# Split store semaphores, gates between taps, and an earlier logarithm and ramp in a fused state-space, attention and expert block

## The chip, the cores and the metric

One core of a Trainium2 chip runs the whole kernel. The metric is the device time of one execution in microseconds (us). TensorE (PE in the profile) multiplies matrices, VectorE (DVE), ScalarE (ACT) and GpSimd (POOL) work on elements, SyncE (SP) issues the transfers (DMA). Each engine runs its own list of instructions in order; semaphores alone order the engines among each other.

## The reference

16 images of 192 channels and 32 x 32 positions pass three residual parts:

```python
x = x + conv_ssm(group_norm(x))       # in_proj, 3x3 depthwise conv, silu, chunked scan, norm, gate by z, out_proj
t = tokens(x)                         # (16, 1024, 192)
t = t + attention(layer_norm(t))      # 6 heads, causal
t = t + experts(layer_norm(t))        # 4 experts, top 2 of a softmax, gelu, 192 -> 768 -> 192
x = from_tokens(t)

# the chunked scan: 8 chunks of 128 tokens, 12 heads, state 32
dt    = softplus(zxbcdt[..., dt columns] + dt_bias)
dA_cs = cumsum(dt * A)                                    # within a chunk
att   = (C @ B.T) * exp(dA_cs[i] - dA_cs[j]) * dt[j]      # j <= i
y     = att @ x + exp(dA_cs) * C @ prev_state             # prev_state carried from chunk to chunk
```

All arithmetic is float32 in effect: weights and activations of most products are split into a high and a low part, hence five matmuls for one product.

## The kernel before

**Stages.** The images run one after the other. `front(it)` is one pass: input projection, convolution, chunk loop, attention and the gates of image `it`, and woven into it the experts of image `it - 1`. Pass 0 has no experts, passes 1 to 14 are a hardware loop on each engine, pass 15 stands behind it, and a tail runs the experts of image 15 alone.

**Experts.** Per image there are 2 halves of 4 experts (8 blocks), each of 6 units. `up(u)` (five matmuls into `h_ps`) is followed by ScalarE's `gelu(u)` (`h_raw`, `h_hi`), POOL's `low_halves` (`h_lo`) and `down(u)` (five matmuls into `y_ps`). After the last downs of a block (`finish`), VectorE's `add_outputs(k)` weights the block's result with the gates and adds it to `acc`; behind blocks 3 and 7 half 0 and half 1 of `acc` are stored (`store`, L417 ff.). A block's first down waits for the add_outputs of the block before (`y_added`).

**The turn between images.** At the end of a pass the gate logits come from 24 small matmuls (bank 2). Then TensorE transposes the token sums `t2` into four banks (`t2t`: two halves, two parts each, banks 3, 0, 1, 2), and ScalarE's `start_sum(n)` copies a half into `acc`, once `out_sent` says that all four transfers of the stores before are done. VectorE does the low part of the next image's input (`gn_low`), add_outputs(7), then the gates (L850 to L873), waiting once for ScalarE's Exp (L1166). The next pass begins with the projections `("proj", m, n)`, 7 tiles of two halves, banks in turn 0, 1, 2, each freed by the reader of the fill before.

**The head of a pass.** Tiles 0 to 3 go through ScalarE (`projected(m)`) into `x_pad`; tiles 4 to 6 are `z`. VectorE convolves each of tiles 0 to 3 in nine taps (L672, L674). Before the taps it runs `spread_gates`: it waits for the gates that TensorE transposed (`gates_across`) and spreads them into `gates_t`. Units 0 to 11 lie between the projections. The time steps `dt` take three VectorE steps (`time_steps(1)` to `(3)`), one behind each of tiles 1 to 3, with a ScalarE Exp and Ln between them. ScalarE's order is silu(0), silu(1), `z` copies, Ln, silu(2), silu(3); each change of function loads a table (ACT_TABLE_LOAD).

**Chunk loop.** For chunk c TensorE does the transposes `xt`, the sums `decay` and `c4`, the exponents `d` from a POOL `ramp` (two affine_selects; one buffer, which lies in the memory of `h_raw`, `h_hi` and `h_lo`), `cb`, and then y(c-1). ScalarE turns `d` into `att` only once y(c-1) has read the old one. Each bank's fills and their readers stand in a table (`psum_plan`), whose order TensorE follows; `drained_act` and `drained_dve` count the reads.

## Time and profile before

| | us |
|---|---|
| median of 3 runs (6761.22 to 6771.68) | 6768.06 |
| profiled execution, its own time | 6768.96 |
| its span, first to last instruction | 6767.2 |
| PE busy | 5864.0 (87%) |
| DVE busy | 4115.9 (61%) |
| ACT busy | 3531.4 (52%) |
| POOL busy | 1580.9 (23%) |

The mean granted TensorE clock is 0.921 of full speed; it takes one of two levels, 1.2 GHz (0.50) and 2.4 GHz (1.00). A timeline merges equal instructions that follow each other (x12 is twelve of them); in brackets stands how long the engine was idle before and what released it. L12 is line 12 of the kernel. The chain of waits is the work that ended last, followed back from the end. A window's row gives the busy time within a stretch.

### The profile page before, as it was taken

To read this page: it belongs to the slowest core of one execution; us is meant where nothing else is said; L and a number is where in the kernel's file an instruction comes from. 1 tells how busy PE (TensorE), PEld (TensorE's weight loads), DVE (VectorE), ACT (ScalarE), POOL (GpSimd) and SP (SyncE) were. 2 spreads that over 40 slices of the span, in tenths; PEclk is the share of its full clock that TensorE was granted. 3 is DMA by queue.
4 is the path that set the end of the run, shared out by engine and by line. 5 is a ranking of instruction groups with operands and counts; after the bars stand their busy time and mean duration, and the time that the engine had idled before them with its cause. 6 is when DMAs were issued, how large, how long until landed. Compare 5 with 4: busy or idle time off the path is not lost.

```text
span 6767.2 us, 104381 instructions
## 1 busy us (share of the span) xinstructions
PE 5864.0 (87%) x33488; PEld 4049.7 (60%) x33488; DVE 4115.9 (61%) x8089; ACT 3531.4 (52%) x6226; POOL 1580.9 (23%) x1252
## 2 busy tenths in 40 slices
PE   4788989889898898988889898898988989889899
PEld 3456556665656666566565666655656565666656
DVE  6556575655666656565665756557565566655652
ACT  2335555555555555545555455555555555555554
POOL 1013131221312213131231312213122131321314
PEclk9779989899898998989989899998989989899999
DMA  1000000000000000000000000000000000000000
GB/s 55 5 8 8 9 8 3 11 8 11 6 3 11 8 11 6 3 11 8 11 6 11 4 8 11 8 9 8 3 11 8 11 6 3 11 8 11 6 3 8
DMA packets 24078, 61.24 MB, mean 9 GB/s; under 512 B 5074, under 2 KB 5972, under 8 KB 23508
## 3 DMA queue, kind: packets, MB, share of 16 engines
q1 hardware_dynamic: 23508, 54.02, 2.8%
q8 instruction: 312, 5.11, 0.3%
q14 instruction: 258, 2.11, 0.1%
HBM read 41.42 MB, written 12.58 MB: 8 GB/s over the span
## 4 chain that ended last, share of the span: by engine, by line
PE 61%; DVE 16%; issue 10%; ACT 9%; POOL 1%; DMA 1%; ACTq 0%; SPq 0%; DVEq 0%; POOLq 0%
PE h_ps L1192 10%; PE front_ps L1192 8%; PE front_ps L1459 6%; DVE xs L674 6%; PE front_ps L1267 4%; PE front_ps L1443 4%; PE h_ps L1430 3%; PE front_ps L1472 3%; PE front_ps L1348 3%; PE front_ps L1351 2%; PE front_ps L1389 2%; PE y_ps L1225 2%; PE y_ps L1229 2%; PE y_ps L1230 2%; PE y_ps L1226 2%
## 5 line engine op out<-in xcount | busy, mean ns | idle before, releaser
L898 POOL TENSOR_TENSOR h_lo<-h_raw,h_hi 128x512 fp32r<-128x512 f32 x768 | 1084.7, 1417 | 4160.4 <-ACT h_hi L978 4160.3
L1192 PE MATMUL h_ps<-ffn_in,w 128*128 128x512 f32 x3840 | 1083.7, 416 | 87.6 <-ACT h_hi L978 51.1
L977 ACT ACTIVATE h_raw<-h_ps,b 128x512 f32<-128x512 f32 x768 | 529.3, 689 | 939.0 <-PE y_ps L1230 616.1
L1192 PEld LDWEIGHTS h_ps<-ffn_in,w 128*128 128x128 f32 x3840 | 724.8, 197 | 288.1 <-ACT h_hi L978 79.7
L997 ACT ACTIVATE probs<-front_ps 128x512 f32<-128x512 f32 (+3 forms) x1152 | 506.7, 489 | 566.8 <-PE front_ps L1446 378.1
L785 DVE TENSOR_REDUCE mx<-h_ps 128x1 f32<-128x512 f32 (+1 forms) x960 | 493.5, 553 | 416.8 <-PE h_ps L1430 260.3
L674 DVE SCALAR_TENSOR_TENSOR xs<-x_pad,conv_w,xs 128x1024 f32<-128x1024 f32 (+1 forms) x512 | 724.3, 1415 | 18.2
L978 ACT ACTIVATE h_hi<-h_ps,b 128x512 fp32r<-128x512 f32 x768 | 524.6, 683 | 0.0
L1459 PE MATMUL front_ps<-probs,ones 128*32 128x512 f32 (+3 forms) x2304 | 506.1, 518 | 0.0
L1459 PE MATMUL front_ps<-probs,v_tok 128*32 128x512 f32 (+3 forms) x2304 | 506.0, 518 | 0.0
L1443 PEld LDWEIGHTS front_ps<-q_t,k_t 98*128 98x128 f32 x1152 | 218.6, 198 | 418.1 <-ACT probs L997 251.3
L1443 PE MATMUL front_ps<-q_t,k_t 98*128 98x512 f32 (+3 forms) x1152 | 435.8, 433 | 21.2 <-ACT probs L997 21.2
L1192 PE MATMUL front_ps<-x_hat,w_in 128*128 128x512 f32 x1120 | 336.9, 458 | 81.9 <-ACT acc L997 59.3
L1225 PE MATMUL y_ps<-h_hi,w 128*128 128x512 f32 x768 | 315.6, 411 | 101.8 <-DVE acc L505 101.8
L1430 PE MATMUL h_ps<-k_t,q_t 96*128 96x512 f32 (+1 forms) x960 | 336.1, 413 | 44.2 <-DVE k_t L778 28.7
L977 ACT ACT_TABLE_LOAD x181 | 232.2, 1283 | 212.6 <-PE h_ps L1192 211.6
L1192 PEld LDWEIGHTS front_ps<-x_hat,w_in 128*128 128x128 f32 x1120 | 249.2, 227 | 154.5 <-ACT acc L997 60.0
L1229 PE MATMUL y_ps<-h_lo,w 128*128 128x512 f32 x768 | 316.6, 412 | 21.6 <-POOL h_lo L898 20.8
L497 DVE SCALAR_TENSOR_TENSOR y_ps<-y_ps,b,gate_rows 128x512 f32<-128x512 f32 x256 | 181.4, 755 | 207.9 <-PE y_ps L1230 205.8
L1226 PE MATMUL y_ps<-h_hi,w 128*128 128x512 f32 x768 | 307.2, 400 | 0.0
L1227 PE MATMUL y_ps<-h_hi,w 128*128 128x512 f32 x768 | 306.9, 400 | 0.0
L1230 PE MATMUL y_ps<-h_lo,w 128*128 128x512 f32 x768 | 304.4, 396 | 0.0
(245 smaller groups left out, 11516.0 us busy)
## 6 DMA issues: line engine op xcount, KB each, us to landing
x_raw<-x_dram SPq DMA_DIRECT2D x16, 512.0 KB, 4.0
x_raw<-x_dram SPq DMA_DIRECT2D x32, 256.0 KB, 5.1
x_res<-x_dram SPq DMA_DIRECT2D x16, 512.0 KB, 3.9
out_dram<-acc SPq DMA_DIRECT2D x32, 256.0 KB, 2.0
group_mean<-group_mean_dram SPq DMA_DIRECT2D x16, 256.0 KB, 6.3
x_res<-x_dram SPq DMA_DIRECT2D x16, 256.0 KB, 4.6
out_dram<-acc SPq DMA_DIRECT2D x32, 128.0 KB, 2.3
w_raw<-w_dram SPq DMA_DIRECT2D x4, 768.0 KB, 4.7
```

The source lines that it names most:

```text
L674: last = v.scalar_tensor_tensor(conv_sum, win, w, conv_sum, ALU.mult, ALU.add)
L785: v.reduce_max(mx[:, k:k + 1], bank(("max", h, k))[:, 0:n], AXX).then_inc(S["drained_dve"], 1)
L898: p.tensor_tensor(h_lo[:, u % 2, :], h_raw[:, u % 2, :], h_hi[:, u % 2, :].bitcast(F32), ALU.subtract).then_inc(S["h_lo_ready"], 1)
L977: s.activation(h_raw[:, u % 2, :], up_ps(u), ACT.Gelu, bias=b1[:, col:col + 1])
L978: s.activation(h_hi[:, u % 2, :], up_ps(u), ACT.Gelu, bias=b1[:, col:col + 1]).then_inc(S["h_hi_ready"], 1)
L997: s.activation(dst, src, func, **kw).then_inc(S["drained_act"], 1)
L1192: last = mm(dst, l, r, start=start and i == 0, stop=stop and i == 4)
L1225: mm(y, w[:, 0:P], h_hi[:, h, :], start=ht == 0, stop=False)
L1229: mm(y, w[:, 0:P], h_lo[:, h, :], start=False, stop=ht == HT - 1)
L1430: last = mm(ps[:, 0:n], q_t[0:3 * AD, h % 2, tok(t)], k_t[0:3 * AD, h % 2, c0:c0 + n], start=True, stop=not diagonal)
L1443: last = mm(ps[:, 0:n], k_t[0:3 * AD + 2, h % 2, tok(t)], q_t[0:3 * AD + 2, h % 2, c0:c0 + n], start=True, stop=not diagonal)
L1459: last = mm(o[r:r + AD, :], w, probs[:, k % 4, 0:n], start=k < 3, stop=k in (4, 10, 11), skip_group_check=True)
```

## The change

- `out_sent` becomes `out_sent_0` and `out_sent_1`, one for each half's two transfers. The four `t2t` fills go to banks 0 to 3 in order and get a drain count of their own (`drained_sum`). ScalarE runs `start_sum(it, 0)` at the end of the pass ahead of the gates' Exp, and `start_sum(it - 1, 1)` in the next pass behind `projected(0)` (after the loop for the last image).
- VectorE runs add_outputs(7) behind the first four gate steps. TensorE runs `gates_across` behind units 0 to 2, into bank 3; `spread_gates` stands behind tap 3 of tile 0.
- ScalarE runs Ln ahead of silu(0); then silu(0) to silu(2), two `z` tiles, silu(3), the last `z` tile. On VectorE `time_steps(3)` and add_outputs(1) stand between the taps 2, 3 and 4 of tile 3.
- POOL makes the first `da_rep` and ramp before it waits for `xt` of chunk 0 and clears `state_bd`. TensorE's `d` of chunk 1 stands behind y(0), in the bank table too.

```diff
@@ psum_plan
-            for g in range(G):
+            for g in range(G if c != 1 else 0):
                 add(("d", c, g), (3, 6, 7)[g], "act")
             add(("cb", c), 4, "dve")
         if c > 0:
             add(("y", c - 1), 2, "dve")
+        for g in range(G if c == 1 else 0):
+            add(("d", c, g), (3, 6, 7)[g], "act")
...
-            add(("t2t", n, b), (3, 0, 1, 2)[2 * n + b], "act")
+            add(("t2t", n, b), 2 * n + b, "sum")
...
+        gates_ps = front_ps[0:32, 3, 256:256 + P]
@@ sync
                 sp.dma_start(out[bass.ds(nx - 1, 1), 0:P, half(n)].rearrange("a c t -> (a c) t"),
-                             acc[:, 0, half(n)]).then_inc(S["out_sent"], 16)
+                             acc[:, 0, half(n)]).then_inc(S[f"out_sent_{n}"], 16)
@@ vector
-                if experts:
-                    spread_gates(it)
                 dve.wait_ge(S["pad_zero"], at(it, "pad_zero", 1))
                 for m in range(CONV_TILES):
...
                         if t < 8:
                             link(last)
+                        if experts and (m, t) == (0, 3):
+                            spread_gates(it)
+                        if (m, t) == (3, 2):
+                            time_steps(3)
+                        if experts and (m, t) == (3, 3):
+                            add_outputs(it, 1)
                     last.then_inc(S["conv_done"], 1)
-                    if m > 0:
+                    if 0 < m < 3:
                         time_steps(m)
                     if experts and m == 1:
                         add_outputs(it, 0)
-
-                if experts:
-                    add_outputs(it, 1)
...
                 if more:
                     gn_low(it + 1)
-                if experts:
-                    add_outputs(it, 7)
-
-
                 dve.wait_ge(S["filled"], full(it, ("gate",)))
...
                 v.tensor_tensor(lgt, lgt, col.unsqueeze(2).to_broadcast([P, CH, EXPERTS]), ALU.subtract).then_inc(S["gate_in"], 1)
+                if experts:
+                    add_outputs(it, 7)
                 dve.wait_ge(S["gate_exp"], at(it, "gate_exp", 1))
@@ gpsimd
-                pool.wait_ge(S["filled"], full(it, ("xt", 0))).then_inc(passed, 1)
-                p.memset(state_bd[:], 0.0).then_inc(S["sbd_ready"], 1)
                 pool.wait_ge(S["da_ready"], at(it, "da_ready", 1)).then_inc(passed, 1)
                 pool.wait_ge(S["da_split"], at(it, "da_split", 1)).then_inc(passed, 1)
                 repeat_da(0)
                 if experts:
                     pool.wait_ge(S["h_used"], prev(it, "h_used", 2 * HT)).then_inc(passed, 1)
                 make_ramp(0)
+                pool.wait_ge(S["filled"], full(it, ("xt", 0))).then_inc(passed, 1)
+                p.memset(state_bd[:], 0.0).then_inc(S["sbd_ready"], 1)
                 repeat_da(1)
@@ scalar
+            def start_sum(it, n):
+
+                act.wait_ge(S[f"out_sent_{n}"], at(it, f"out_sent_{n}", 0))
+                for b in range(2):
+                    act.wait_ge(S["filled"], full(it, ("t2t", n, b)))
+                    scale = {} if b == 0 else {"scale": strict[:, REST - 1:REST]}
+                    s.activation(acc[:, b, half(n)], bank(("t2t", n, b)), ACT.Copy, **scale).then_inc(S["drained_sum"], 1)
...
                 projected(0)
+                if experts:
+                    start_sum(it - 1, 1)
                 for u in first[:3]:
...
+                act.wait_ge(S["dt_one"], at(it, "dt_one", 1))
+                s.activation(dt_tmp[:, 3], dt_tmp[:, 2], ACT.Ln).then_inc(S["dt_log"], 1)
                 silu(0)
                 silu(1)
-                for m in range(4, CONV_TILES + G):
-                    projected(m)
-                act.wait_ge(S["dt_one"], at(it, "dt_one", 1))
-                s.activation(dt_tmp[:, 3], dt_tmp[:, 2], ACT.Ln).then_inc(S["dt_log"], 1)
                 silu(2)
+                projected(4)
+                projected(5)
                 silu(3)
+                projected(6)
...
+                start_sum(it, 0)
                 act.wait_ge(S["gate_in"], at(it, "gate_in", 1))
                 s.activation(gt[:, 1], gt[:, 0], ACT.Exp).then_inc(S["gate_exp"], 1)
-                start_sum(0)
-                start_sum(1)
@@ tensor
             def gates_across(nx):
                 pe.wait_ge(S["gates_ready"], prev(nx, "gates_ready", 1))
-                pe.wait_ge(S["drained_act"], prev(nx, "drained_act", RANK[("t2t", HALVES - 1, 1)] + 1))
-                nc.tensor.transpose(front_ps[0:32, 2, 0:P], gates[:].rearrange("p c e -> p (c e)"), ident[:]).then_inc(S["gt_filled"], 1)
+                pe.wait_ge(S["drained_sum"], prev(nx, "drained_sum", RANK[("t2t", HALVES - 1, 1)] + 1))
+                nc.tensor.transpose(gates_ps, gates[:].rearrange("p c e -> p (c e)"), ident[:]).then_inc(S["gt_filled"], 1)
...
                     if experts:
-                        if m == 0:
-                            gates_across(it)
                         if m == 2:
                             finish(it, 0)
                         if m == 4:
                             finish(it, 1)
                         for u in range(3 * m, 3 * m + 3 if m < 4 else 0):
                             unit(it, u)
+                        if m == 0:
+                            gates_across(it)
...
-                        pe.wait_ge(S["ramp_ready"], at(it, "ramp_ready", 2 * (c + 1)))
...
+                        if c != 1:
+                            exponent_sums(c)
...
                         last.then_inc(S["filled"], 1)
+                        if c == 1:
+                            exponent_sums(c)
```

`exponent_sums(c)` is the removed code (the wait for the ramp, then six matmuls into three banks) under a name.

## Rows read from the trace of the kernel before

**Rows 1.** Chain of waits over the whole run: start us, us, what; two of its stores
```profile
2101.70 3.41 DMA out_dram<-acc
...
2514.20 3.41 DMA out_dram<-acc
```

**Rows 2.** Timeline, turn between images: start us, us, engine, line, operation [idle before <-releaser]
```profile
2509.53 2.42 PE L1267 MATMUL front_ps<-ident,x 128*128 128x128 f32 x12
...
2509.93 1.42 DVE L497 SCALAR_TENSOR_TENSOR y_ps<-y_ps,b,gate_rows 128x512 f32<-128x512 f32 x2
...
2512.70 0.68 DVE L509 TENSOR_TENSOR acc<-acc 64x512 f32<-64x512 f32 x1
...
2513.88 1.11 PE L1267 MATMUL front_ps<-ident,x 128*128 128x128 f32 x4 [1.93 <-DVE gt L851]
...
2514.08 0.19 DVE L854 TENSOR_TENSOR gt<-gt,ln_t 128x32 f32<-128x32 f32 x1
...
2517.70 0.60 ACT L997 ACTIVATE acc<-front_ps 128x512 f32<-128x512 f32 x1 [3.17 <-DMA out_dram<-acc]
...
2518.93 4.64 PE L1192 MATMUL front_ps<-x_hat,w_in 128*128 128x512 f32 x10 [3.94 <-ACT acc L997]
```

**Rows 3.** Timeline, gates and first units of the new image
```profile
2523.82 0.28 DVE L516 CAST gates_t<-front_ps 32x128 fp32r<-32x128 f32 x1 [5.99 <-PE front_ps L1250]
...
2525.28 0.74 DVE L672 TENSOR_SCALAR xs<-x_pad,conv_w 128x1024 f32<-128x1024 f32 x1
...
2526.97 0.68 ACT L978 ACTIVATE h_hi<-h_ps,b 128x512 fp32r<-128x512 f32 x1
...
2527.70 1.43 PE L1192 MATMUL h_ps<-ffn_in,w 128*128 128x512 f32 x5 [1.64 <-ACT h_hi L978]
...
2530.20 0.39 PE L1230 MATMUL y_ps<-h_lo,w 128*128 128x512 f32 x1
```

**Rows 4.** Stretches, TensorE alone: us from:to, length, busy (instructions), granted clock, DMA
```profile
2551.60:2558.70 7.10, 0.09 (x1) 0.70 0.00 0
...
2582.90:2586.00 3.10, 0.02 (x1) 0.85 0.00 0
```

**Rows 5.** Timeline, last convolution tile and the logarithm
```profile
2574.19 7.18 DVE L674 SCALAR_TENSOR_TENSOR xs<-x_pad,conv_w,xs 128x512 f32<-128x512 f32 x8
...
2576.22 2.20 ACT L1032 ACTIVATE xs<-xs,conv_b 128x1024 f32<-128x1024 f32 x2
...
2577.90 0.39 PE L1230 MATMUL y_ps<-h_lo,w 128*128 128x512 f32 x1
...
2583.57 1.28 ACT L1061 ACT_TABLE_LOAD   x1
...
2585.18 0.26 DVE L654 TENSOR_TENSOR dt_t<-dt_t,x 128x96 f32<-128x96 f32 x1 [3.82 <-ACT x L1061]
```

**Rows 6.** Timeline, first chunks
```profile
2590.24 1.57 POOL L922 TENSOR_SCALAR_AFFINE_SELECT ramp<-da_hi 128x1536 fp32r<-128x1536 f32 x1
...
2599.80 0.73 PE L1334 MATMUL front_ps<-ramp,strict_r 128*128 128x512 f32 x2
...
2601.40 0.48 PE L1339 MATMUL h_ps<-x,xs 32*128 32x128 f32 x2
...
2604.30 0.55 PE L1267 MATMUL front_ps<-ident,xs 128*128 128x128 f32 x3
...
2606.04 0.73 PE L1334 MATMUL front_ps<-ramp,strict_r 128*128 128x512 f32 x2
...
2610.49 0.35 PE L1355 MATMUL front_ps<-x_w,x 128*32 128x96 f32 x8
```

**Rows 7.** Chain of waits, VectorE's taps: start us, us, what
```profile
2527.38 1.29 DVE xs L674
...
2530.93 2.21 DVE xs L674
...
2539.22 0.76 DVE xs L672
```

More of the change, by code:

```diff
@@ L137 @@
 NF = len(FILLS)
-ORDER = {who: [n for n, f in FILLS.items() if f[2] == who] for who in ("act", "dve")}
+ORDER = {who: [n for n, f in FILLS.items() if f[2] == who] for who in ("act", "dve", "sum")}
 RANK = {n: i for who in ORDER for i, n in enumerate(ORDER[who])}
@@ L289, in bank @@
             return front_ps[:, b] if b < 4 else h_ps[:, b - 4] if b < 6 else y_ps[:, b - 6]
-        PER = {"filled": NF, "drained_act": len(ORDER["act"]), "drained_dve": len(ORDER["dve"]),
-               "dve_step": DVE_STEPS, "act_step": 0, "x_in": 48, "xres_in": 32, "out_sent": 64,
+        PER = {"filled": NF, "drained_act": len(ORDER["act"]), "drained_dve": len(ORDER["dve"]), "drained_sum": len(ORDER["sum"]),
+               "dve_step": DVE_STEPS, "act_step": 0, "x_in": 48, "xres_in": 32, "out_sent_0": 32, "out_sent_1": 32,
                "gn_stats": 1, "gn_sq": 1, "gn_filled": 2, "gn_read": 2, "gn_root": 1, "xn_ready": 1, "xhi_ready": 1, "xhat_ready": 1,
@@ L394, in _ @@
                     sp.dma_start(w_raw[:, k % 2, :, 0:n], src).then_inc(raw_in[k % 2], 16)
-            sp.sem_inc(S["out_sent"], 64)
+            sp.sem_inc(S["out_sent_0"], 32)
+            sp.sem_inc(S["out_sent_1"], 32)
             def load_image(i):
@@ L420, in store @@
                 sp.dma_start(out[bass.ds(nx - 1, 1), 0:P, half(n)].rearrange("a c t -> (a c) t"),
-                             acc[:, 0, half(n)]).then_inc(S["out_sent"], 16)
+                             acc[:, 0, half(n)]).then_inc(S[f"out_sent_{n}"], 16)
                 sp.dma_start(out[bass.ds(nx - 1, 1), P:C_MODEL, half(n)].rearrange("a c t -> (a c) t"),
-                             acc[P - REST:P, 1, half(n)]).then_inc(S["out_sent"], 16)
+                             acc[P - REST:P, 1, half(n)]).then_inc(S[f"out_sent_{n}"], 16)
             sp.wait_ge(prepared, 1)
@@ L442, in _ @@
             store(images, 1)
-            sp.wait_ge(S["out_sent"], 64 * (images + 1))
+            sp.wait_ge(S["out_sent_0"], 32 * (images + 1))
+            sp.wait_ge(S["out_sent_1"], 32 * (images + 1))
         @block.vector
@@ L512, in spread_gates @@
             def spread_gates(nx):
-                rows = front_ps[0:32, 2, 0:P]
+                rows = gates_ps
                 dve.wait_ge(S["gt_filled"], prev(nx, "gt_filled", 1))
@@ L1157, in front @@
                     gn_high(it + 1)
-                def start_sum(n):
-                    act.wait_ge(S["out_sent"], prev(it, "out_sent", 64))
-                    out_of(("t2t", n, 0), acc[:, 0, half(n)], bank(("t2t", n, 0)))
-                    out_of(("t2t", n, 1), acc[:, 1, half(n)], bank(("t2t", n, 1)), scale=strict[:, REST - 1:REST])
+                start_sum(it, 0)
                 act.wait_ge(S["gate_in"], at(it, "gate_in", 1))
                 s.activation(gt[:, 1], gt[:, 0], ACT.Exp).then_inc(S["gate_exp"], 1)
-                start_sum(0)
-                start_sum(1)
             gn_root(0)
@@ L1177, in _ @@
                 front(images - 1, True, False)
+            start_sum(images - 1, 1)
             for k in range(BLOCKS):
@@ L1281, in front @@
                     for n in range(HALVES):
-                        if experts and (m, n) == (1, 0):
-                            pe.wait_ge(S["gt_step"], prev(it, "gt_step", 2))
                         pe.wait_ge(reader(before(("proj", m, n))), freed(it, ("proj", m, n)))
@@ L1287, in front @@
                     if m == 1:
+                        if experts:
+                            pe.wait_ge(S["gt_step"], prev(it, "gt_step", 2))
                         pe.wait_ge(reader(before(("dt",))), freed(it, ("dt",)))
@@ L1306, in front, with exponent_sums @@
                 mm(bank(("ends",))[:, 0:CH * NH], strict[:], da_t[:].rearrange("p c h -> p (c h)"), start=True, stop=True).then_inc(S["filled"], 1)
+                def exponent_sums(c):
+                    pe.wait_ge(S["ramp_ready"], at(it, "ramp_ready", 2 * (c + 1)))
+                    if experts and c == 0:
+                        pe.wait_ge(S["y_added"], prev(it, "y_added", 2))
+                    for g in range(G):
+                        pe.wait_ge(reader(before(("d", c, g))), freed(it, ("d", c, g)))
+                        for k in range(2):
+                            last = mm(bank(("d", c, g)), strict_r[:], ramp[:, k, g * HPG:(g + 1) * HPG, :], start=k == 0, stop=k == 1)
+                        last.then_inc(S["filled"], 1)
                 pe.wait_ge(S["silu_done"], at(it, "silu_done", CONV_TILES))
@@ L1327, in front @@
                                             ident[r:r + D_STATE, r:r + D_STATE]).then_inc(S["filled"], 1)
-                        pe.wait_ge(S["ramp_ready"], at(it, "ramp_ready", 2 * (c + 1)))
-                        if experts and c == 0:
-                            pe.wait_ge(S["y_added"], prev(it, "y_added", 2))
-                        for g in range(G):
-                            pe.wait_ge(reader(before(("d", c, g))), freed(it, ("d", c, g)))
-                            for k in range(2):
-                                last = mm(bank(("d", c, g)), strict_r[:], ramp[:, k, g * HPG:(g + 1) * HPG, :], start=k == 0, stop=k == 1)
-                            last.then_inc(S["filled"], 1)
+                        if c != 1:
+                            exponent_sums(c)
                         if c > 0:
```

5 lines of the change are left out of this document (3 added, 2 removed).

## The prediction

> **What bounds the kernel now.** I read the chain of waits first, over the whole run: the same store of the output stands in it once per image, 412.5 us apart [rows 1], so 14 loop passes and the last image repeat one pattern, and I worked on one pass (2500 to 2913 us). Then the timeline at its head, engine by engine. No engine bounds a pass: the chain changes hands, and the change touches four handovers.
>
> First, the turn between images. VectorE has split the next image's input by 2509.9, but TensorE's first projection starts at 2518.93, after 3.94 us idle on a ScalarE copy of the residual sum (`acc`) [rows 2]. That copy waited 3.17 us for the landing of the output store, which could only be issued when VectorE had finished add_outputs(7) at 2513.38 [rows 2]. One semaphore counts both halves' stores, so half 0, long free, waits for half 1.
>
> Second, the head of the convolution. VectorE sits idle 5.99 us (from 2517.83) for the transposed gates, spends 2523.82 to 2525.28 on them, then starts its taps [rows 3]. From there VectorE sets the pace of two tiles: TensorE later sits empty from 2551.6 to 2558.7 [rows 4], until add_outputs(0), queued behind two tiles, frees its accumulator. So what VectorE gains ahead of tile 0's last taps arrives there.
>
> Third, the logarithm: its table load starts at 2583.57, behind six `z` copies, and VectorE waits 3.82 us for it [rows 5], with add_outputs(1) and the ramp behind it. Fourth, the chunk loop begins with a POOL ramp of two pieces of 1.57 us [rows 6] on the path.
>
> **The change part by part, in the old clock of this pass.**
>
> *Turn.* The four gate steps behind add_outputs(7) take 2514.27 - 2513.38 = 0.89 us [rows 2]. They now run at 2509.93 ahead of it, so the gate bank is free at about 2510.8 and the 16 transposes run in one piece: 12 in 2.42 and 4 in 1.11 us from 2509.53 [rows 2], to about 2513.0. Half 0's two copies (0.60 each, [rows 2]) fit between: done by 2511.9. The table load (1.28, [rows 5]) and Exp end near 2513.5, under add_outputs(7), which now ends at 2513.38 + 0.89 = 2514.27; uncovered, they would cost that load's 1.3 us. VectorE's total up to the gates is unchanged (2517.8). TensorE starts the projection at 2513.0, 5.9 us sooner. The jump back of the loop is not visible: it lies inside the 3.94 us wait, so its cost is 0 to 3.9. I take 0, since TensorE started as soon as the copy had ended. Projection: 4.64 us at the low clock, as now, to 2517.65; one copy, 0.6: taps start at 2518.3 instead of 2525.28.
>
> *The wait put in its place.* ScalarE now waits for half 1's store after its two projection copies, ahead of gelu(0). Release came 2517.70 - 2513.38 = 4.32 us after add_outputs(7) [rows 2]; now 2514.27 + 4.32 = 2518.6, when ScalarE has just come free (2518.3), so 0.3 us of it shows. Queued behind it: two copies (to 2519.9), a table load (to 2521.2), gelu(0), a pair of 1.3 us, to 2522.45. Behind that TensorE has up(2) and down(0) (2527.70 to 2530.59, 2.9 us now, [rows 3]; 0.3 less with POOL undisturbed) and, new in this place, the gates' transpose (0.4): gates at 2525.5. VectorE does taps 0 to 3 (0.74 [rows 3] and 3 x 1.3 [rows 7]) until 2523.0, waits 2.6 us in spread_gates, works 1.46 (2523.82 to 2525.28), and starts tap 4 at 2527.05. Before: 2530.93 [rows 7]. Gain 3.9. A tap beside a POOL `h_lo` takes 2.21, alone 1.29 [rows 7]; taps 4 to 8 take 2539.22 - 2530.93 = 8.3 now [rows 7], with two such; the stall swallows one, so 0.8 more. **Turn and head: 4.7 us per image.** Bounds: with TensorE at the low clock in up(2) and down(0), ten matmuls at 0.23 more, 2.4; with the full 3.9 of a loop jump in front, about 1. Above, 6, if the last taps meet no POOL work.
>
> *Logarithm.* Silu started at 2576.22 behind its load [rows 5]; the logarithm takes that place and ends at 2574.94 + 1.28 + 0.3 = 2576.5. VectorE's tile 3: taps 0 to 2 end at 2576.0 (0.90 per tap, 7.18 for eight, [rows 5]), 0.5 wait, four time steps 1.3 (0.26 each and their gaps), tap 3: 2578.7. add_outputs(1) follows without a wait, its last down ends at 2578.3 [rows 5]; 2.7 us as for add_outputs(7) [rows 2], to 2581.4; taps 4 to 8, 4.5: 2585.9. Price: the `z` copies now stand behind three Silus (load 1.28 and 3 x 1.1 from 2576.5: 2581.1), so TensorE's second `z` tile finds its bank taken and waits about 2.2 us; its last tile then ends near 2585.2, still hidden under tile 3. Silu(3), an estimated 0.7 (half a tile), and one copy 0.6: first chunk transpose at 2587.2.
>
> *Ramp and the order in the chunk loop.* Ramp 0 starts with the same signal as add_outputs(1), the last down of block 1, near 2578.7, and ends near 2581.8, off the path. `state_bd`'s clearing moves behind it, and only y(0) wants it. Steps at full clock, from start to start: transposes, decay and c4 2606.04 - 2604.30 = 1.74; exponent sums d 2601.40 - 2599.80 = 1.6; cb and y 2604.30 - 2601.40 = 2.9 [rows 6]. So from 2587.2: 1.74, d(0) 1.6, cb 0.45, then VectorE's mask and products (2.2) beside TensorE's next transposes: y(0) may start near 2594.1 and end at 2596.7. Now the moved piece: d(1) follows y(0), 1.6, and only then POOL may overwrite the ramp, 3.1 and 0.15 for the handover, then d(2) 1.6, cb and y(1) 2.9: 9.4 us from y(0) to y(1), against a chain over ScalarE of 6.5 per chunk (2604.30 to 2610.84, [rows 6]). y(1) ends at 2606.4 instead of 2610.84; I count the reordering as costing 1 to 1.5 us against d(1) ahead of y(0), inside that sum. Later chunks have d(c) ahead of y(c-1) as before and give nothing more. **Logarithm and ramp: 4.4 us.** Bounds: at half clock xt, decay, c4 and d(0) take 3.3 more, leaving 1.1; above, 5. I take full clock: five matmuls behind a gap of 1.64 us still took 1.43 us, the full pace [rows 3], while in a gap of 3.1 us the granted clock fell (mean 0.85) [rows 4]; the new gap is 2.2, nearer to the first, with 3.5 us of matmuls behind it.
>
> *A rule against it.* Beside POOL work a tap takes 2.21 us instead of 1.29 [rows 7], and ramp 0 now lies in tile 3. The Trainium skill (SBUF — State Buffer, Who interferes with whom) says that a VectorE instruction with two SBUF inputs and a GpSimd instruction that reads SBUF block each other for a whole instruction, and that one with a single SBUF input is free of it. By that rule the taps block and add_outputs, which reads PSUM, does not, so ramp 0 is free as long as it lies under add_outputs(1).
>
> **The sum.** 4.7 + 4.4 = 9.1 us, in 15 images with experts: 136.5. Image 0 has neither the turn nor the experts, and its ramp no cover but taps; I take 0, bounds -3 and +3. Tail: half 1's store is issued 0.9 later, one pair of copies stands behind it instead of two: 0. The profiled execution took 6768.96 us (span 6767.2 and 1.8 around it), the median of the runs is 6768.06, so one prediction serves both: 6768.96 - 136.5 = **6632**.
>
> **The rivals.**
> - *Ramp or clock at the chunk loop's head.* Half clock (1.1), or the ramp's 3.1 us on the taps (4.4 - 3.1 = 1.3): 15 x 5.8 to 6.0 = 87 to 90, about 6680. For: the clock did fall over 3.1 us [rows 4], and taps do slow beside POOL [rows 7]. Against: a shorter gap, and one signal for ramp and add_outputs.
> - *Gates late.* First part 2.4 or 1: 15 x 6.8 or 5.4, 6667 or 6688. For: spread_gates now hangs on store, gelu and down(0). Against: TensorE's gap before up(2) is about 2.2 us.
> - *The wait is moved, not removed.* If tap 4 starts as long after the store's landing as now (13.2 us), the first part is -0.9 and the sum 15 x 3.5: 6716. With half clock at the chunk loop too: 15 x 0.2, 6766, no change.
> - *Slower: the chunk loop in the low clock.* d(0) and d(1), dense matmuls ahead of y(0) now, are broken up. At half clock TensorE needs 2 x 6.24 = 12.5 per chunk instead of the chain's 6.5, 6.0 lost; from 9.1 / 6.0 = 1.5 chunks on it decides. Three chunks: 15 x (18 - 9.1) = 133, 6902. Against: once fed, the loop leaves TensorE hardly a gap.
>
> **How the numbers follow.** Forecast 0.53; head of the chunk loop 0.17; gates late 0.14; wait moved 0.05, and with half clock 0.05; slower 0.06. Differences of 0.2% (13.5 us) are about what can be told from no change. Faster 0.53 + 0.17 + 0.14 + 0.05 = 0.89, same 0.05, slower 0.06. The range goes from both upper bounds (15 x 11 + 3 = 168, 6601) to the moved wait, 6716, and leaves 0.11 out above.
>
> **What would show it.** The first projection right behind the transposes; ScalarE's wait for the store under 1 us and behind the projection copies; a VectorE wait of about 2.6 us between taps 3 and 4 of tile 0; the logarithm ahead of all Silus with a VectorE wait near 0.5; TensorE waiting about 2 us at the second `z` tile; ramp 0 under add_outputs(1); a ramp wait ahead of d(2); passes of about 404 us. It is wrong if the gap between those taps exceeds 7 us, or if the granted clock in the chunk loop is 0.5 beyond chunk 1.

## The result, and the profile after

The changed kernel takes **6714.95 us** (median of four runs, 6710.91 to 6735.73) against 6765.82 us of the kernel before beside it: ratio 0.9931, 95% interval 0.9909 to 0.9953. It is faster, but by 51 us where 136.5 were forecast. The profiled execution is the longest of the four, 6735.73 us (span 6734.0), so its passes show the loss at its largest.

Before, all 14 passes of the loop took 412.2 to 413.4 us. After, they fall apart: the fourteen take 416.2, 409.0, 405.7, 406.4, 406.9, 405.6, 407.0, 416.3, 416.5, 416.3, 409.6, 408.8, 407.1 and 413.5 us. The best ones are near the forecast "about 404"; five are longer than any pass before. So something costs time that not every pass pays.

**The turn.** Timeline of the changed kernel at the head of the pass whose first tap is at 2909.26 us, the same place as [rows 2, 3] (start us, us, engine, line, operation, idle before and releaser):

```profile
2898.41 3.54 PE L1277 MATMUL front_ps<-ident,x 128*128 128x128 f32 x16
...
2902.95 2.58 PE L1202 MATMUL front_ps<-x_hat,w_in 128*128 128x512 f32 x10 [1.01 <-issue]
...
2906.57 0.60 ACT L1005 ACTIVATE acc<-front_ps 128x512 f32<-128x512 f32 x1 [0.41 <-DMA out_dram<-acc]
...
2909.26 0.75 DVE L675 TENSOR_SCALAR xs<-x_pad,conv_w 128x1024 f32<-128x1024 f32 x1 [2.98 <-issue]
...
2910.05 5.75 DVE L677 SCALAR_TENSOR_TENSOR xs<-x_pad,conv_w,xs 128x1024 f32<-128x1024 f32 x3
...
2915.84 0.28 DVE L521 CAST gates_t<-front_ps 32x128 fp32r<-32x128 f32 x1
...
2917.94 3.91 DVE L677 SCALAR_TENSOR_TENSOR xs<-x_pad,conv_w,xs 128x1024 f32<-128x1024 f32 x3
```

All 16 transposes run in one piece, and the projection follows them after 1.01 us instead of 3.94. ScalarE's wait for the store has shrunk from 3.17 to 0.41 us and stands behind the projection's copies. VectorE no longer waits 5.99 us for the gates. Two things differ from the forecast. The first tap comes after 2.98 us of "issue"; the chain of waits of the same pass (start us, us, what) says what that is:

```profile
2906.08 0.06 DVE gates L877
...
2906.17 0.06 DVEq L884
2906.23 2.83 issue
2909.06 0.05 DVEq L884
...
2909.26 0.77 DVE xs L675
...
2910.05 1.30 DVE xs L677
2911.37 2.21 DVE xs L677
2913.60 2.21 DVE xs L677
2915.84 0.29 DVE gates_t L521
```

L884 is VectorE's loop: the last instruction of its body, 2.83 us, then the first of the next image. In the kernel before this jump lay inside the 5.99 us. And the three taps ahead of the gates now run beside GpSimd's `h_lo`, two of them at 2.21 us, after which the gates are there without a wait.

**Logarithm and ramp.** Timeline of the same pass, last convolution tile and first chunk (answers to [rows 5, 6]):

```profile
2959.90 1.28 ACT L1072 ACT_TABLE_LOAD   x1
...
2961.58 0.26 DVE L659 TENSOR_TENSOR dt_t<-dt_t,x 128x96 f32<-128x96 f32 x1
...
2963.66 1.54 POOL L926 TENSOR_SCALAR_AFFINE_SELECT ramp<-da_hi 128x1536 fp32r<-128x1536 f32 x1
...
2963.93 1.42 DVE L502 SCALAR_TENSOR_TENSOR y_ps<-y_ps,b,gate_rows 128x512 f32<-128x512 f32 x2 [0.59 <-DVE xs L677]
...
2965.16 1.54 POOL L926 TENSOR_SCALAR_AFFINE_SELECT ramp<-da_lo 128x1536 fp32r<-128x1536 f32 x1
2965.25 1.28 DVE L510 TENSOR_TENSOR acc<-y_ps,acc 128x512 f32<-128x512 f32 x2
...
2966.55 5.31 PE L1202 MATMUL front_ps<-x_hat,w_in 128*128 128x512 f32 x15 [2.14 <-ACT z_t L1010]
```

As forecast, the logarithm runs ahead of the Silus, the first ramp lies under add_outputs(1), which keeps its pace (1.42 and 1.28 us, for two instructions each, as without the ramp beside it), and TensorE waits 2.14 us for the `z` tile's bank.

**The chunk loop** is where the passes part. Stretches of TensorE (us from:to, length, busy and instructions, granted clock, DMA share, GB/s): the first three lines are of this pass, 63 to 71, 80 to 92 and 92 to 104 us after its first tap; the last three are the same stretches of the next pass, which takes 416.3 us:

```profile
2972.26:2980.26 8.00, 7.10 (x49) 1.00 0.00 0
...
2989.26:3001.26 12.00, 11.66 (x114) 1.00 0.01 3
3001.26:3013.26 12.00, 11.33 (x112) 1.00 0.00 1
...
3379.23:3387.23 8.00, 8.00 (x30) 0.57 0.01 2
...
3396.23:3408.23 12.00, 12.00 (x63) 0.53 0.01 1
3408.23:3420.23 12.00, 12.00 (x62) 0.50 0.01 1
```

In the long pass TensorE runs chunks 2 to 4 at a granted clock of 0.50, that is 1.2 GHz instead of 2.4, and is busy without a gap. Its chain of waits there:

```profile
3394.43 1.56 POOL ramp L926
3396.10 0.73 PE front_ps L1325 x2
3396.83 1.50 PE y_ps L1325 x4
3398.33 0.72 PE h_ps L1354 x2
...
3406.39 1.15 PE front_ps L1325 x2
3407.54 1.71 PE y_ps L1325 x4
...
3417.30 1.15 PE front_ps L1325 x2
3418.45 1.71 PE y_ps L1325 x4
```

From the exponent sums of one chunk to those of the next it is 3417.30 - 3406.39 = 10.91 us, all of it TensorE; the chain over ScalarE at full clock takes 6.5 [rows 6]. Ahead of it TensorE stood 1.76 us idle for the ramp of chunk 2, the wait that the new order of d(1) puts there.

The passes sort themselves by this. Their mean granted clock from 80 to 104 us after the first tap is 0.52 to 0.57 in the five long ones (413.5 to 416.5 us), 0.86 in the one of 409.6 us, 0.93 in those of 409.0 and 408.8 us, and 0.96 to 1.00 in the six of 405.6 to 407.1 us. The suspicion: the new order doesn't cost 1 to 1.5 us, it costs the clock.

### The profile page after: what moved, and what is told of

Same layout as the page of the kernel before. It is cut to its first block, busy times and chain, and to the rows that moved or that the text cites. A ratio compares the mean times of both kernels' runs of the same rounds, so it can differ in the third digit from the quotient of the medians.

```text
span 6734.0 us, 104385 instructions
## 1 busy us (share of the span) xinstructions
PE 5874.3 (87%) x33488; PEld 4062.5 (60%) x33488; DVE 4111.9 (61%) x8089; ACT 3501.2 (52%) x6210; POOL 1582.0 (23%) x1252
## 4 chain that ended last, share of the span: by engine, by line
PE 59%; DVE 20%; issue 10%; ACT 8%; DMA 1%; POOL 1%; DVEq 0%; ACTq 0%; SPq 0%; POOLq 0%
PE h_ps L1202 10%; DVE xs L677 9%; PE front_ps L1476 6%; PE front_ps L1202 6%; PE front_ps L1277 4%; PE front_ps L1460 4%; PE h_ps L1447 3%; PE front_ps L1489 3%; PE front_ps L1363 3%; PE front_ps L1366 2%; PE front_ps L1406 2%; PE y_ps L1235 1%; PE y_ps L1239 1%; PE y_ps L1240 1%; PE y_ps L1236 1%
## 5 line engine op out<-in xcount | busy, mean ns | idle before, releaser
L677 DVE SCALAR_TENSOR_TENSOR xs<-x_pad,conv_w,xs 128x1024 f32<-128x1024 f32 (+1 forms) x512 | 697.8, 1363 | 16.6
L1239 PE MATMUL y_ps<-h_lo,w 128*128 128x512 f32 x768 | 317.9, 414 | 20.8 <-POOL h_lo L902 20.8
L1010 ACT ACTIVATE att<-front_ps 128x512 f32<-128x512 f32 x128 | 76.4, 597 | 478.7 <-PE front_ps L1370 397.3
```

The source lines that it names most:

```text
L677: last = v.scalar_tensor_tensor(conv_sum, win, w, conv_sum, ALU.mult, ALU.add)
L1010: s.activation(dst, src, func, **kw).then_inc(S["drained_act"], 1)
L1239: mm(y, w[:, 0:P], h_lo[:, h, :], start=False, stop=ht == HT - 1)
```

## The experiments

Each stands against the kernel before that ran beside it (medians 6763 to 6770 us). Line numbers are each kernel's own.

| kernel | median us | ratio (95% interval) |
|---|---|---|
| changed | 6714.95 | 0.9931 (0.9909 to 0.9953) |
| d1_first | 6635.84 | 0.9810 (0.9797 to 0.9824) |
| turn_only | 6713.35 | 0.9925 (0.9912 to 0.9939) |
| log_ramp_only (new order) | 6723.23 | 0.9939 (0.9926 to 0.9953) |
| log_ramp_alone (old order) | 6666.53 | 0.9856 (0.9842 to 0.9871) |
| fill_ramp_gap | 6673.13 | 0.9864 (0.9849 to 0.9879) |
| fill_z_gap | 6708.38 | 0.9916 (0.9903 to 0.9929) |
| changed_held_clock | 6672.88 | 0.9856 (0.9839 to 0.9872) |
| d1_first_held_clock | 6621.79 | 0.9795 (0.9782 to 0.9808) |
| log_early_only | 6693.01 | 0.9893 (0.9877 to 0.9908) |
| d1_first_cut_moved | 6626.26 | 0.9796 (0.9783 to 0.9808) |
| cut_moved_held_clock | 6609.28 | 0.9766 (0.9753 to 0.9779) |
| before_cut_moved | 6728.93 | 0.9941 (0.9928 to 0.9954) |

And where in a pass the time lies, from the instructions of each trace: medians over the passes 1 to 13, in us. The marks are the end of the seventh chunk's y of the image before, the first tap of tile 0, the first taps of tiles 1 and 3, the first chunk's transposes, and the ends of y(0) and y(1); each column is the time since the mark before.

| kernel | y(6) to first tap | to tile 1 | to tile 3 | to first chunk | to y(0) | to y(1) |
|---|---|---|---|---|---|---|
| before | 294.5 | 13.9 | 34.5 | 14.6 | 16.0 | 6.5 |
| changed | 289.0 | 15.2 | 34.6 | 13.2 | 11.0 | 12.1 |
| turn_only | 289.4 | 15.2 | 34.6 | 14.4 | 16.0 | 6.5 |
| log_ramp_only | 294.3 | 13.9 | 34.5 | 13.1 | 10.5 | 10.1 |
| log_ramp_alone | 293.4 | 13.9 | 34.5 | 13.1 | 11.7 | 6.5 |
| d1_first | 288.1 | 15.2 | 34.6 | 13.1 | 12.6 | 6.5 |
| d1_first_held_clock | 288.7 | 15.2 | 35.0 | 12.2 | 11.5 | 6.5 |
| changed_held_clock | 290.0 | 15.2 | 34.6 | 13.3 | 9.8 | 10.2 |
| d1_first_cut_moved | 285.8 | 16.2 | 34.5 | 13.2 | 13.6 | 6.5 |

**1. The order of d(1) undone, all else as changed.**

```diff
-    for g in range(G if c != 1 else 0):
+    for g in range(G):
...
-                        if c != 1:
-                            exponent_sums(c)
+                        exponent_sums(c)
```

> The changed kernel with one part undone: d of chunk 1 ahead of y(0) again. Theory A (the reordering makes POOL's ramp for chunk 2 late, and in the wait of about 1.8 us ahead of d(2) TensorE's clock falls): that wait goes, y(1) comes 1.3 us sooner, and the passes of 416 us go too: all passes near 404 to 406, about 6650 to 6670. Theory B (the clock falls in the waits ahead of the chunk loop, at the z tiles and ahead of the first transposes, whatever the order): passes still spread from 405 to 416, within 10 us of 6715. Theory C (the reordering pays): slower than the changed kernel, about 6740.

6635.84 us, below theory A's 6650 to 6670: this one edit is worth 79 us. That it lands near the forecast of 6632 is luck, as that forecast was made with the new order; with the old one its own price of 1 to 1.5 us would give 6610 to 6617. No pass is longer than 406.0, none has a low clock behind the second chunk, and y(0) to y(1) takes 6.5 us instead of 12.1. The stretches of TensorE from 80 to 92 and 92 to 104 us after the first tap at 4493.62 us:

```profile
4573.62:4585.62 12.00, 11.33 (x105) 1.00 0.01 1
4585.62:4597.62 12.00, 11.66 (x113) 1.00 0.01 1
```

**2. The turn alone** (semaphores, gates between the taps, the new place of add_outputs(7) and of half 1's copies; nothing of the second half). The undoing of the second half, in words; d(1) is as in experiment 1:

```diff
-                   time_steps(3) after tap 2 of tile 3, add_outputs(it, 1) after tap 3
+                   time_steps(3) and add_outputs(it, 1) behind tile 3
-                   repeat_da(0), make_ramp(0) ahead of the state_bd memset
+                   state_bd memset ahead of repeat_da(0), make_ramp(0)
```

> The kernel before with the first half of the change alone: split store semaphores, gates between taps, add_outputs(7) behind the first gate steps; logarithm, ramp and chunk order as before. If the turn is worth the 4.2 us per image that the changed kernel's trace shows at tile 3: 15 x 4.2 = 63, about 6703, all passes alike near 409. If the forecast's 4.7: 6695. If the wait is only moved: 6750 or more.

6713.35 us, 51 less than before, 3.4 for each of 15 images: less than the 4.2 that the trace had promised, and far from a wait that is only moved (6750). The table has 5.1 us sooner at the first tap and 1.3 given back up to tile 1.

**3. Logarithm, ramp and the new order alone, the turn as before.**

```diff
-            act.wait_ge(S[f"out_sent_{n}"], ...)
+            act.wait_ge(S["out_sent"], ...)
-                        if experts and (m, t) == (0, 3):
-                            spread_gates(it)
+                if experts:
+                    spread_gates(it)
```

> The kernel before with the second half alone: logarithm ahead of the Silus, time steps and add_outputs(1) between taps, first ramp early, d of chunk 1 behind y(0). The forecast gave it 4.4 us per image at full clock: about 6700. Theory A and B (the clock falls at or in the chunk loop): what is left of the changed kernel's gain once the turn's 63 us are taken off, -51 + 63 = +12: about 6778, with passes of different lengths.

6723.23 us, 41 less than before and between the two expectations. Here no pass goes wrong: all take 407 to 410 us. From the first chunk to y(1) they take 20.6 us against 18.1 in experiment 4, which is 57 us faster.

**4. The same with the old order of d(1).**

```diff
-    for g in range(G if c != 1 else 0):
+    for g in range(G):
```

> The kernel before with the logarithm and the first ramp moved into the last tile, and nothing else: d(1) stays ahead of y(0), one semaphore for the output, gates ahead of the first tap. Theory A (the two halves add up as long as d(1) stands ahead of y(0); the new order of d(1) is what makes them disturb each other): the 6636 us kernel is 128 us below the kernel before, the turn alone gives 51 of it, so this one gives about 77: 6680 to 6695 us. Theory B (the logarithm and ramp alone give 41 us as measured with the new order, and the gain of the 6636 us kernel comes from the two halves together): about 6723 us. The prediction's 4.4 us for each of 15 images would be 6698 us.

6666.53 us: 97 less than before, more than either theory, or 6.5 an image. From tile 3 to y(1) it takes 31.3 us against 37.0 before, 5.8 less by the unrounded medians. Stretches of TensorE in the pass with its first tap at 1676.88 us, 56 to 61 and 63 to 71 us after it:

```profile
1732.88:1737.88 5.00, 4.86 (x14) 0.66 0.00 0
1739.88:1747.88 8.00, 6.80 (x34) 1.00 0.00 0
```

The clock falls right behind the 2.14 us wait for the `z` tile, under the projection's last tiles, where tile 3's taps hide it, and is back for the chunks. In the kernel before, the first chunk ran at the low clock (the same 63 to 71 us after the first tap at 2525.28 us):

```profile
2588.28:2596.28 8.00, 6.24 (x18) 0.50 0.00 0
```

So the turn brings 51 us alone, the second half 97 with the old order and 41 with the new one; both together bring 128 with the old order, 20 less than their sum, and 51 with the new one.

**5. Constant matmuls in the wait for the ramp of chunk 2** (changed kernel, 7 matmuls that nobody reads ahead of d(2)).

```diff
+                    if c == 2:
+                        pe.wait_ge(reader(before(("d", c, 0))), freed(it, ("d", c, 0)))
+                        for k in range(7):
+                            mm(bank(("d", c, 0)), w_in[:, 0, 0:P], w_in[:, 0, 0:512], start=True, stop=True)
                     pe.wait_ge(S["ramp_ready"], at(it, "ramp_ready", 2 * (c + 1)))
```

> The changed kernel with seven matmuls of constants (128 x 512, 0.23 us each at full clock) put on TensorE in its wait for the ramp of chunk 2, into the bank that d(2) overwrites; nothing else differs. Theory A with the clock as the cause: the clock stays at 1.00 behind that point, the passes of 416 us go, about 6690. If TensorE's low clock there costs nothing, or is set earlier (theory B): no change, 6715 within 10, or slower by up to 1.6 us per pass (6740) where the seven run at half clock.

6673.13 us: work added to an idle stretch makes the kernel 42 us faster. All passes take 403 to 407 us. In the pass with its first tap at 3301.75 us the seven matmuls lie ahead of d(2):

```profile
3378.25 1.89 PE L1322 MATMUL front_ps<-w_in 128*128 128x512 f32 x7
3380.01 0.73 PE L1329 MATMUL front_ps<-ramp,strict_r 128*128 128x512 f32 x2
```

The stretches that had a clock of 0.53 and 0.50 in the changed kernel are at 1.00 here:

```profile
3383.06:3393.06 10.00, 9.66 (x99) 1.00 0.01 2
3393.06:3405.06 12.00, 11.34 (x110) 1.00 0.01 2
```

The wait is as long: d(2) starts 1.93 us after the start of the chunk's last transpose (3380.01 - 3378.08), against 2.00 in the long pass above (3396.10 - 3394.10). Only TensorE isn't idle in it, and from 80 to 104 us after the first tap the mean granted clock is 1.00 in all 15 passes. So the late fall needs the idle stretch. It doesn't follow every time: four of the changed kernel's short passes, and all 14 passes of experiment 3's loop, had the 1.76 us without a fall behind it. The size fits: the eight longer passes of the changed kernel exceed the mean of the six short ones by 54.6 us in all, and the two profiled executions (6735.73 and 6675.76 us) are 60.0 apart.

**6. Constant matmuls in the wait for the `z` tile** (changed kernel, 9 of them ahead of the second half of projection tile 5).

```diff
+                        if experts and (m, n) == (5, 1):
+                            for k in range(9):
+                                mm(up_ps(12), w_in[:, 0, 0:P], w_in[:, 0, 0:512], start=True, stop=True)
```

> The changed kernel with 9 constant matmuls of 512 columns more per image (2.0 us, into a bank that nobody reads) in the 2.1 us in which TensorE waits for the bank of the z tile. In the changed kernel the passes in which the granted clock falls right at this gap (at +57 us from the first tap, back at +61) are the short ones of 406 us, and those in which it falls at +63 us, ahead of the first chunk, are the long ones of 416 us. Theory A (the time of the fall decides: each pass has a fall somewhere ahead of the chunk loop, and the one that comes later reaches the wait for the second ramp): with this gap filled the early fall is gone, no pass is of the short kind, most are of 412 to 417 us, and the time rises from 6715 to about 6740 to 6790 us, though idle time was removed. Theory B (any gap filled keeps the clock up): the time falls towards the 6673 us of the kernel whose ramp wait was filled, 6670 to 6690 us.

6708.38 us; its interval overlaps that of the changed kernel. Theory A's rise didn't come: that a later fall follows from a missing early one has fallen. Theory B's gain didn't come either. This gap filled alone settles nothing: a pass of 402.9 us (no fall up to the end of the chunk loop) stands beside one of 415.1.

**7. All three waits filled** (changed kernel, the edits of experiments 5 and 6, and 8 matmuls in the wait for the last Silu).

```diff
+                if experts:
+                    for k in range(8):
+                        mm(up_ps(12), w_in[:, 0, 0:P], w_in[:, 0, 0:512], start=True, stop=True)
                 pe.wait_ge(S["silu_done"], at(it, "silu_done", CONV_TILES))
```

> The changed kernel, new order of d(1) included, with constant matmuls in all three idle stretches of TensorE around the head of the chunk loop (9, 8 and 7, none of which anybody reads). It is the 6622 us kernel with d(1) behind y(0). Theory A (the new order costs the prediction's 1 to 1.5 us of each of 15 images by itself, and the rest of its 79 us came through the clock): 6622 + 15 to 22 = 6637 to 6645 us. Theory B (it costs 2.5 us of each image by itself, the 37 us by which the kernel with its ramp wait filled stands above the one with d(1) first): about 6659 us.

6672.88 us, 51 above experiment 8 and beyond both theories. Experiment 5 had 6673.13 with the ramp's wait filled alone, so the other two waits give nothing here. The table has what is left of the new order: to y(0) and y(1) 20.0 us against 18.0, so 2.0 of an image by itself, and 1.3 more by the next image's first tap. Part of the 2.0 is the clock again: 10 of the 15 passes with experts have one fall from 71 to 75 us after the first tap, behind a wait of 0.74 us for VectorE that the new order leaves between chunk 1's operands and its `cb`; the passes without that fall lose about 0.9 (18.9 us to y(1) against 18.0), and take 9.4 us from y(0) to y(1), the forecast's figure. Stretch and wait in the pass with its first tap at 1677.92 us:

```profile
1748.90:1751.90 3.00, 3.00 (x29) 0.57 0.03 5
```

```profile
1747.61 0.48 PE L1364 MATMUL h_ps<-x,xs 32*128 32x128 f32 x2 [0.74 <-DVE att L721]
```

**8. d(1) first, both remaining waits filled**: experiment 1 with the edit of experiment 6 and this one.

```diff
+                if experts:
+                    for k in range(8):
+                        mm(up_ps(12), w_in[:, 0, 0:P], w_in[:, 0, 0:512], start=True, stop=True)
```

> The 6636 us kernel (d(1) ahead of y(0), VectorE's jump where it was) with the same 17 constant matmuls in the waits of 2.15 and 2.70 us. There 4 of 14 passes have a clock of 0.94 in the chunks (2.2 us longer up to the end of the second chunk than those at 1.00) and 6 have 0.97 (0.4 us longer). Theory A: 4 x 2.2 + 6 x 0.4 = 11 us less: about 6625 us, 6615 to 6630. Theory B: 6632 to 6640 us. The difference to the kernel with the jump moved is then the price of VectorE's jump by itself: 14 x 1.4 us or more (20 us) by theory A, since only the clock had taken back its gain.

6621.79 us, near theory A's 6625: the chunks run at 1.00 in every pass. The 14 us below experiment 1 are not clear of noise: the runs lie from 6620.62 to 6635.61, those of experiment 1 from 6623.99 to 6646.51, and the intervals overlap.

**9. Only the logarithm early** (d(1) first, ramp 0 back behind the first transposes; the edit in words).

```diff
-                repeat_da(0) ... make_ramp(0) ahead of the wait for xt(0) and the memset
+                behind them
```

> The 6636 us kernel with the first ramp back behind the first chunk's transposes and GpSimd's memset, so that of the second half only the logarithm and what follows it is early. Theory A (the prediction's: the early ramp is worth the time from the first transposes to the first exponent sums, since POOL's repeat 1.57 us, memset and ramp then lie on the path again, 3 to 4 us in each of 15 images, the early logarithm alone little): 6680 to 6700 us. Theory B (the ramp is made in time anyway, since y(0) has other inputs to wait for, and the gain is the logarithm's): 6630 to 6645 us.

6693.01 us: the early ramp is worth 57 us, 3.8 an image, as theory A had it. From the first chunk to y(0) it takes 15.7 us against 12.6, with TensorE idle for the ramp again (pass with its first tap at 4128.20 us):

```profile
4195.39 1.22 PE L1323 MATMUL front_ps<-ramp,strict_r 128*128 128x512 f32 x2 [0.95 <-POOL ramp L924]
```

These two matmuls take 1.22 us instead of 0.73: the clock is low here, so not all of the 57 us is the ramp's own time.

**10. VectorE's jump moved** (on experiment 1). The loop body is cut ahead of the last head's output, where VectorE waits over 9 us; the edit in words.

```diff
-                with dve.Fori(1, images - 1) as it:
-                    front(it, True, True)
+                first part of front(1)
+                with dve.Fori(1, images - 1) as it:
+                    second part of front(it); first part of front(it + 1)
+                second part of front(images - 1)
```

> The changed kernel with d(1) ahead of y(0) again (the 6636 us kernel), in which VectorE's loop body is cut at another place: it now runs from the wait for the last head's output of image i to the same wait of image i+1, so that its jump back falls where VectorE stands idle for over 9 us. What is computed, and the order on every engine, is the same. Theory A (VectorE's jump back, 2.87 us of issue ahead of the first tap in the pass at 4493.62 us, is on the path): the tile x_pad that the first tap reads is there at 4491.11 us in that pass, so each of the 14 passes through the loop becomes about 2.4 us shorter, 34 us in all: about 6602 us; less, down to 6616 us, if gates that now arrive later than VectorE wants them make it wait between taps 3 and 4. Theory B (the stretch is shown as issue, but something else holds the first tap): no change, 6630 to 6642 us.

6626.26 us: 10 less than experiment 1 instead of 20 to 34, and not clear of noise, as the intervals overlap. The first tap comes 2.7 us sooner behind the projection, but then the gates aren't there. Groups of VectorE's waits (line, releaser: us in all, times, longest), first of experiment 1, then of this kernel:

```profile
DVE xs L673 <- issue: 38.3, 13, 3.2
```

```profile
DVE gates_t L519 <- PE front_ps L1269: 43.4, 15, 4.3
```

43.4 / 15 = 2.9 us per image of waiting for the gates have taken the place of 38.3 / 13 = 2.9 us of jump. Theory A had the jump right and named this wait, but allowed it 1.0 us an image at most (6616 against 6602). The taps ahead of the gates, now clear of GpSimd's `h_lo`, are what is gained: tile 1 begins 1.3 us sooner (302.0 us after y(6) instead of 303.3). Up to y(0) 1.0 of it is lost again (13.6 us instead of 12.6).

**11. The same with both waits filled**, as in experiment 8; the edit in words.

```diff
+                        if experts and (m, n) == (5, 1):
+                            9 matmuls into up_ps(12)
...
+                if experts:
+                    8 matmuls into up_ps(12)
```

> The 6626 us kernel (d(1) ahead of y(0), VectorE's jump moved) with constant matmuls that nobody reads in two idle stretches of TensorE: 9 in the 2.14 us wait for the bank of the z tile, 8 in the 1.76 us wait for the last Silu ahead of the first chunk. In that kernel 9 of 14 passes through the loop have a granted clock of 0.94 from the first chunk to the seventh (0.50 from +64 to about +71 us after the first tap) and reach the end of the second chunk 33.3 us after the last tile's first tap, where the passes at 1.00 take 31.0. Theory A (the fall comes from the idle stretches, and costs these 2 us): 9 passes of about 2 us less and 3 of 0.4 us less: about 6606 us, 6595 to 6612. Theory B (the fall follows something else than idle time there): 6622 to 6630 us.

6609.28 us, the fastest kernel of the study and inside theory A's 6595 to 6612; but it is 12.5 below experiment 8, less than the 20 that theory A had asked for the jump by itself. Its passes spread from 398.9 to 405.8 us: the four above 403 need 287.2 to 288.5 us from y(6) to the next first tap, with the clock low for 30.7 to 33.4 of them, the others 284.7 to 285.9 us with 23.9 to 27.3 (passes 1 to 13). So the clock has a share in this difference too. Timeline of VectorE in a pass of it:

```profile
2872.65 0.75 DVE L673 TENSOR_SCALAR xs<-x_pad,conv_w 128x1024 f32<-128x1024 f32 x1 [0.26 <-ACT x_pad L1019]
2873.44 3.93 DVE L675 SCALAR_TENSOR_TENSOR xs<-x_pad,conv_w,xs 128x1024 f32<-128x1024 f32 x3
2880.63 0.28 DVE L519 CAST gates_t<-front_ps 32x128 fp32r<-32x128 f32 x1 [3.26 <-PE front_ps L1269]
```

No issue ahead of the taps, three taps at 1.31 each, and then the wait that the prediction had put between taps 3 and 4.

**12. The same cut in the kernel before**; the edit in words.

```diff
-                    front(it, True, True)
+                    second part of front(it); first part of front(it + 1)
```

> The kernel before, with only VectorE's loop body cut at that other place. Theory A (in the kernel before, the jump back lay inside the 5.99 us for which VectorE waited ahead of the first tap, and cost nothing): no change, 6755 to 6770 us. Theory B (the jump cost its 2.8 us in the kernel before as well): about 6764 - 14 x 2.8 = 6725 us.

6728.93 us. Theory B named the number, but not for its reason: the 1.5 us from the gates to the first tap are as before, and from the first tap to y(1) it is 0.4 us less. The time went between y(6) and the next projection: 286.0 us instead of 288.3, 32 us in 14 passes. Two stretches of TensorE there, 359 to 368.5 and 389 to 400.5 us after the first tap of pass 4, first of the kernel before, then of this one:

```profile
2058.50:2068.00 9.50, 8.29 (x34) 0.64 0.47 140
2088.50:2100.00 11.50, 8.97 (x55) 0.85 0.00 1
```

```profile
2056.60:2066.10 9.50, 8.93 (x47) 0.82 0.48 141
2086.60:2098.10 11.50, 10.86 (x57) 0.70 0.06 23
```

The falls of the clock lie elsewhere and last differently, in work that the edit doesn't touch: here it is back sooner in the first stretch and down longer in the second. From y(6) to the next first tap the clock is low for 32.3 us on average instead of 35.7. By the two levels, 3.4 us at the low clock can cost at most an estimated 1.7 of the 2.3 us, so this explains a part of the 34.5 us at best; the rest is open, and neither was tested.

## Why the prediction was right in direction and wrong in size

- **The projection right behind the transposes, the store's wait under 1 us**: as forecast, 1.01 and 0.41 us.
- **The loop's jump taken as 0**: on TensorE it was 1.01 us. On VectorE, of which the step didn't speak, it is 2.8 us and stands on the chain, so the first tap comes 5.5 us sooner (294.5 to 289.0), not 7.0.
- **A wait of 2.6 us in spread_gates**: it is at most 0.7 us in the changed kernel, in two of 14 passes, and nothing in the others, as the jump and two slow taps fill that time; experiments 10 and 11 show it as soon as the jump is gone. First tap to tap 4 is 8.68 us, forecast 8.75.
- **Turn and head, 4.7**: y(6) to tile 3 went from 342.9 to 338.8, 4.1. The turn alone gives 3.4 of an image in the total.
- **Logarithm ahead of the Silus, `z` wait of 2.2, ramp under add_outputs(1)**: as forecast; VectorE didn't wait 0.5 but had the logarithm in time, and the first chunk comes 1.4 sooner against tile 3 (forecast 1.15). The Trainium skill (SBUF — State Buffer, Who interferes with whom) says that a VectorE instruction with two SBUF inputs contends with a GpSimd instruction that reads SBUF, and one with at most one SBUF input, outside its 2-port perf modes, does not. The trace agrees: the taps, of the first kind, took 2.21 us beside `h_lo`, and add_outputs, which takes its other input from PSUM, kept its 1.42 and 1.28 us beside the ramp.
- **"I count the reordering as costing 1 to 1.5 us"**: this is the step that failed. It measured 79 us over the run, 5.3 of an image. With the old order the second half alone brings 6.5 of an image and y(1) 5.8 sooner, what 4.4 plus the 1 to 1.5 come to. With all three waits filled the order still costs 51 us: 2.0 of an image up to y(1), 1.3 behind it. Where the clock stays at 1.00 up to y(1) (four passes of experiment 7) the order costs 0.9 there, and y(0) to y(1) takes the forecast 9.4 us; in the changed kernel it takes 12.1. So at full clock the steps were sized about right, and the term missed what the wait does to the clock.
- **"I take full clock"**: this failed with it. It was argued for the gap at the `z` tile alone, and the ramp wait ahead of d(2), which the same text forecast, was not asked about the clock. At the `z` tile the clock did fall in experiment 4, and cost nothing, since it was back before the chunks. Behind the ramp's 1.76 us it fell too, and stayed low through three chunks in the worst passes.
- **"The wait is moved, not removed", 6716**: within 2 us of the measured time, by luck. It put the first part at -0.9 us; 4.1 were gained up to tile 3, and the turn alone brings 51 us.
- **"Against: once fed, the loop leaves TensorE hardly a gap"**: the slower rival was given 0.06 for the run as a whole. Its mechanism came, in 5 of the 14 passes of the profiled execution, with 10.9 us per chunk, 1.75 times the 6.24 that the rival had doubled to 12.5. It should have stood as a loss in some passes, not as a result for all. "Wrong if the granted clock in the chunk loop is 0.5 beyond chunk 1" named the right sign, and it came.

What stays open: why the same waits of 2.1, 1.8 and 0.7 us drop the clock in one pass and not in the next. An earlier fall has a part in it: in the changed kernel and experiment 6, ten passes had a low clock from 63 or 64 to 70 or 71 us after the first tap, and in all ten it fell again behind the ramp's wait; in seven it fell at 71 us for 3.4 us, and in none of these behind that wait. Open too is why the turn, which alone leaves the chunk loop as it was, lets the new order go wrong in five passes when in experiment 3 it goes wrong in none; and where behind y(1) the last 1.3 us go. From y(6) to the next first tap the clock is low for 30.2 us a pass in experiment 7 and for 26.5 in experiment 8, so it may be the clock again; that wasn't tested.

## What to carry to other kernels

An edit that opens a wait of TensorE ahead of dense work is not priced by the length of the wait: look how much matmul work stands behind it, ask what that takes at half clock, and whether another chain then hides it. Undo the parts of a combined change one by one, even those that look like housekeeping: the two halves here were each good, and one line about an order took back most of it. Where a jump or a wait leaves the path, name the next to arrive before counting it as gained, and judge an edit of half a per cent by the stretch that it touches and not by the total.

## What was not expected of the hardware

- The same idle stretch of TensorE, 1.76 us, was followed by a granted clock of 0.50 for 4 us or less in one pass and for over 20 in another (80 to 104 us after the first tap of the pass at 3316.23 us), with TensorE busy throughout, and by none in a third. A fall also came behind one of 0.74 us (experiment 7).
- Seven matmuls that nobody reads, in one wait, gave 42 us; seventeen in the two other waits gave nothing clear of noise in the d(1)-first kernel (14 us), and nothing beside the seven (experiment 7).
- VectorE's jump back to the loop's head takes 2.8 us on the chain, TensorE's showed as 1.01.
